# A feed-forward stage on one chunk counter: tap work on VectorE, rounding on GpSimd and ScalarE, half-words as TensorE weights

## Chip, core and metric

The kernel runs on one core of one Trainium2 chip. The metric is the device time of one execution in microseconds (us). TensorE (PE in the rows, PEld its weight loads), VectorE (DVE), ScalarE (ACT) and GpSimd (POOL) each work through a queue of their own in order and meet only at semaphores.

## The reference, cut to what matters

64 sequences of 128 tokens with 256 features pass four residual layers: attention, a quantised feed-forward (the stage changed here), attention again, and a mixture of experts. The feed-forward layer, on a normalised input:

```
act_quant(x): scale = 127 / max|x| over the last axis; round(x * scale) / scale
h = bit_linear(x, w1)             # act_quant(x) times ternary weights, 256 -> 1024
h = depthwise_conv1d(h, conv_w, conv_b)   # three taps along the 128 tokens
h = silu(h)
return bit_linear(h, w2)          # act_quant(h) times ternary weights, 1024 -> 256
```

Rounding is done by adding and subtracting a large float. The second act_quant needs the maximum over all 1024 hidden features of a token before any of them can be rounded.

## The kernel before

`bitnet_stage` takes the tokens in 16 groups of 512 (4 sequences) and the hidden features in 8 chunks of 128, so there are 128 chunks of 128 x 512 numbers. Each engine has its own program, written out without loops. It is a double loop: step j, and inside it c from 0 to 7. At each (j, c) an engine does its part of chunk c of group j-1 and of chunks that lie fixed numbers of slots behind. I call one such (j, c) a slot.

One chunk goes through: first product on TensorE into PSUM (`b_hid`, L942); on ScalarE the centre tap with bias into `b_hidden` (L1120) and the left tap into `b_shifted` (L1123); on VectorE the right tap added to `b_hidden` (L1011); on GpSimd `b_shifted` added (L1161); SiLU on ScalarE two slots later (L1103); transposes on TensorE (L964) and the maximum on VectorE (L1026) three slots later. When all 8 chunks of a group have their maximum, the token scales are made, spread and copied (L1034 to L1039, L991, L1143). 13 slots behind, GpSimd multiplies the chunk by the scales (L1168), 14 behind VectorE rounds it into `b_ints` (L1018), and TensorE takes the second product from it (L955). VectorE adds the result to x (L1061) and takes statistics (L1087).

In between, the input of the group after next is prepared, once in 8 slots: ScalarE centres it (L1110), VectorE finds its scales (L1043 to L1054), ScalarE scales it (L1130), VectorE rounds it (L1083), ScalarE scales it back (L1135), TensorE turns it in two halves (L975), and of each half ScalarE copies the high part (L1147) and VectorE the low part (L1091).

Of the kernel before, what the change touches and what calls it, by code (L numbers as in the profile page):

```python
# [17 lines left out]
F16 = mybir.dt.float16  # L18
I32 = mybir.dt.int32
U32 = mybir.dt.uint32  # L20
ALU = mybir.AluOpType
# [36 lines left out]
MAGIC = 12582912.0  # L58

# [811 lines left out]
def bitnet_stage(nc, io, m):  # L871

    lag, head = 4, 4
    with ExitStack() as ctx:
# [6 lines left out]
        def bank(name, dt=F32):  # L893
# [3 lines left out]
        hid, magic = [bank("hid0"), bank("hid1")], bank("magic")  # L897
# [9 lines left out]
        shifted = sb("shifted", [P, 2, GW])  # L907
        hidden = sb("hidden", [P, 2, HC, GW])
        chunk_peaks = sb("chunk_peaks", [P, HC, GT])
        scales = sb("scales", [P, 2, GW])  # L910
        ints = sb("ints", [P, HC, GW], F16)

        (cent_ok, in_ok, scaled_ok, xint_ok, xs_ok, x_turn, hi_ok, lo_ok, hid_ok, tap_r, tap_l, conv_ok, hidden_ok,
         peak_turn, peak_ok, mid_ok, back_ok, spread_ok, scales_ok, mult_ok, ints_ok, half_ok, fin_ok) = (sem(n) for n in (
             "cent_ok", "in_ok", "scaled_ok", "xint_ok", "xs_ok", "x_turn", "hi_ok", "lo_ok", "hid_ok", "tap_r", "tap_l", "conv_ok",
             "hidden_ok", "peak_turn", "peak_ok", "mid_ok", "back_ok", "spread_ok", "scales_ok", "mult_ok", "ints_ok", "half_ok", "fin_ok"))
        IN, MID = 5, 3
        deviation, level_ok = deviation_signals(sem, "deviation"), sem("level_ok")

        def chunk_behind(j, c, slots):
            back, n = divmod(c - slots, HC)
            return j - 1 + back, 1 - back, n

        with nc.Block() as block:
# [7 lines left out]
            def _(pe):  # L934
                def first_product(t, u, c):
                    if c == 0:
                        reach(pe, lo_ok, 2 * t + 2)

                    reach(pe, tap_r, t * HC + (c - 1))
                    for d in range(DC):  # L940
                        for part in range(2):
                            last = nc.tensor.matmul(hid[c % 2][:, :], w1t[:, d, c * P:(c + 1) * P],  # L942
                                                    x_turned[:, u % 2, d, part, :, :].rearrange("p t k -> p (t k)"),
                                                    start=(d == 0 and part == 0), stop=(d == DC - 1 and part == 1))
                    last.then_inc(hid_ok, 1)

                def second_product(t, half):

                    reach(pe, ints_ok, t * HC + (half + 1) * HC // 2)
                    if half == 0:  # L950
                        reach(pe, fin_ok, t)
                    for c in range(half * HC // 2, (half + 1) * HC // 2):
                        for k in range(GT):

                            last = nc.tensor.matmul(out[k // 2][:, (k % 2) * D:(k % 2 + 1) * D], ints[:, c, k * P:(k + 1) * P], w2t[:, c, :],  # L955
                                                    start=(c == 0 and k % 2 == 0), stop=(c == HC - 1), skip_group_check=True)
                    last.then_inc(half_ok, 1)

                def turn_hidden(t, u, c):

                    reach(pe, hidden_ok, t * HC + (c + 1))
                    reach(pe, peak_ok, t * HC + (c - 1))
                    for k in range(GT):
                        last = nc.tensor.transpose(peaks[c % 2][:, k * P:(k + 1) * P], hidden[:, u % 2, c, k * P:(k + 1) * P], m.ident32[:, :])  # L964
                    last.then_inc(peak_turn, 1)

                def turn_input(j, d):

                    if d == 0:
                        reach(pe, xs_ok, j + 1)  # L970
                        if inside(j - 2, GROUPS):
                            reach(pe, scales_ok, j - 1)
                    reach(pe, lo_ok, 2 * j + d)
# [4 lines left out]
                def step(j, u):  # L978
                    for c in range(HC):
                        if inside(j - 1, GROUPS):  # L980
                            first_product(j - 1, u - 1, c)
                        t, back, n = chunk_behind(j, c, 3)
                        if inside(t, GROUPS):
                            turn_hidden(t, u - back, n)
                        if c in (3, 7) and inside(j - 3, GROUPS):
                            second_product(j - 3, c // 4)
                        if c == 4 and inside(j - 2, GROUPS):
                            reach(pe, mid_ok, (j - 2) * MID + MID)
                            reach(pe, lo_ok, 2 * (min(j, GROUPS) if isinstance(j, int) else j))
                            for k in range(GT):  # L990
                                last = nc.tensor.matmul(x_ps[:, k * P:(k + 1) * P], scale_mid[:, k:k + 1].broadcast_to([P, P]),  # L991
                                                        m.ident32[:, :], start=True, stop=True)
                            last.then_inc(spread_ok, 1)
                        if c in (5, 6) and inside(j, GROUPS):
                            turn_input(j, c - 5)

                write_steps(step, 2, GROUPS, lag)

            @block.vector
            def _(dve):  # L1000
                nc.vector.memset(magic[:, 1:2], 1.0 / 127.0).then_inc(level_ok, 1)
                nc.vector.memset(magic[:, 0:1], MAGIC).then_inc(level_ok, 1)

                deviation_chain(nc, dve, m, deviation, -0.5)
                dve.wait_ge(level_ok, 2)

                def convolve(t, u, c):

                    reach(dve, tap_l, t * HC + (c + 1))
                    dst = hidden[:, u % 2, c, :].rearrange("p (t k) -> p t k", k=P)[:, :, 0:P - 1]  # L1010
                    nc.vector.scalar_tensor_tensor(out=dst, in0=hid[c % 2][:, :].rearrange("p (t k) -> p t k", k=P)[:, :, 1:P],  # L1011
                                                   scalar=taps[:, c, 2:3], in1=dst, op0=ALU.mult, op1=ALU.add).then_inc(tap_r, 1)

                def round_hidden(t, u, n):
                    reach(dve, mult_ok, t * HC + (n + 1))
                    if n % (HC // 2) == 0:
                        reach(dve, half_ok, 2 * t - 1 + 2 * n // HC)
                    nc.vector.scalar_tensor_tensor(out=ints[:, n, :], in0=hidden[:, u % 2, n, :], scalar=MAGIC,  # L1018
                                                   in1=magic[:, 0:1].broadcast_to([P, GW]), op0=ALU.add, op1=ALU.subtract).then_inc(ints_ok, 1)

                def largest(t, u, c):

                    reach(dve, peak_turn, t * HC + (c + 1))
                    if c == 0:
                        reach(dve, mid_ok, t * MID)
                    nc.vector.tensor_reduce(chunk_peaks[:, c, :], peaks[c % 2][:, :].rearrange("p (t k) -> p t k", k=P), AX.X, ALU.max,  # L1026
                                            apply_absolute_value=True).then_inc(peak_ok, 1)

                def token_scales(t, u):
# [6 lines left out]
                    nc.vector.scalar_tensor_tensor(out=peak_mid[:], in0=peak_mid[:], scalar=1e-5, in1=magic[:, 1:2].broadcast_to([P, GT]),  # L1036
# [4 lines left out]
                def input_scales(j):  # L1041
                    reach(dve, cent_ok, j + 1)
                    nc.vector.tensor_reduce(peak_in[:], centred[:], AX.X, ALU.max, apply_absolute_value=True).then_inc(in_ok, 1)  # L1043
                    reach(dve, in_ok, j * IN + 1)
                    nc.vector.tensor_tensor(peak_in[:], peak_in[:], m.rstd[:, j, :], ALU.mult).then_inc(in_ok, 1)
                    reach(dve, in_ok, j * IN + 2)
                    nc.vector.scalar_tensor_tensor(out=peak_in[:], in0=peak_in[:], scalar=1e-5, in1=magic[:, 1:2].broadcast_to([P, GT]),
                                                   op0=ALU.max, op1=ALU.mult).then_inc(in_ok, 1)
                    reach(dve, in_ok, j * IN + 3)
                    nc.vector.reciprocal(scale_in[:], peak_in[:]).then_inc(in_ok, 1)  # L1050
                    reach(dve, xs_ok, j)
                    nc.vector.tensor_tensor(back_in[:], peak_in[:], in_back[:, 0:1].broadcast_to([P, GT]), ALU.mult)
                    reach(dve, in_ok, j * IN + 4)
                    nc.vector.tensor_tensor(scale_in[:], scale_in[:], m.rstd[:, j, :], ALU.mult).then_inc(in_ok, 1)  # L1054

                def finish(t, u):
                    reach(dve, half_ok, 2 * t + 2)
                    reach(dve, back_ok, t + 1)
                    for k in range(GT):
                        x = m.x[:, t * GT + k, :]  # L1060
                        last = nc.vector.scalar_tensor_tensor(out=x, in0=out[k // 2][:, (k % 2) * D:(k % 2 + 1) * D],  # L1061
                                                              scalar=back_mid[:, u % 2, k:k + 1], in1=x, op0=ALU.mult, op1=ALU.add)
                    last.then_inc(fin_ok, 1)

                def step(j, u):
                    for c in range(HC):
                        if inside(j - 1, GROUPS):
                            convolve(j - 1, u - 1, c)
                        t, back, n = chunk_behind(j, c, 14)
                        if inside(t, GROUPS):  # L1070
                            round_hidden(t, u - back, n)
                        t, back, n = chunk_behind(j, c, 3)
                        if inside(t, GROUPS):
                            largest(t, u - back, n)
# [683 lines left out]
```

## Time and profile before

| | us |
|---|---|
| three runs | 1648.96, 1650.88, 1654.89 |
| median | 1650.88 |
| profiled execution, first to last instruction (its span) | 1650.3 |
| feed-forward stage in it, from its first instructions to the last statistics | 346 to 796 |
| right tap of chunk 0, chunk 15, chunk 127 | 365.40, 409.44, 765.43 |

The profile gives the span of its execution and no other time of it. It lies 0.6 us under the median of the runs.

### The profile page before, as it was taken

To read this page: it belongs to the slowest core of one execution; us is meant where nothing else is said; L and a number is where in the kernel's file an instruction comes from. 1 tells how busy PE (TensorE), PEld (TensorE's weight loads), DVE (VectorE), ACT (ScalarE), POOL (GpSimd) and SP (SyncE) were. 2 spreads that over 40 slices of the span, in tenths; PEclk is the share of its full clock that TensorE was granted. 3 is DMA by queue.
4 is the path that set the end of the run, shared out by engine and by line. 5 is a ranking of instruction groups with operands and counts; after the bars stand their busy time and mean duration, and the time that the engine had idled before them with its cause. 6 is when DMAs were issued, how large, how long until landed. Compare 5 with 4: busy or idle time off the path is not lost. (4 is left out here: it accounts for less than half of the span.)

```text
span 1650.3 us, 46085 instructions
## 1 busy us (share of the span) xinstructions
PE 1314.9 (80%) x16924; PEld 967.9 (59%) x16924; DVE 1356.3 (82%) x2826; ACT 1220.5 (74%) x2099; POOL 892.7 (54%) x1075
## 2 busy tenths in 40 slices
PE   1699999946676676666599999999996962999997
PEld 0577777723444444444367676767765851888785
DVE  7799999946888888888589999999982782888885
ACT  1699999969878787784388888888875740666664
POOL 1365655515777777778233443443421475666665
PEclk9999999979999999998699999999996665999999
DMA  9400000063000000000000000000000122233321
GB/s 312 148 4 3 4 3 4 3 195 106 1 1 1 1 1 1 1 1 1 19 3 3 3 3 3 23 22 22 22 3 1 47 95 96 87 97 102 99 75 28
DMA packets 64217, 67.87 MB, mean 41 GB/s; under 512 B 14091, under 2 KB 59663, under 8 KB 64016
## 3 DMA queue, kind: packets, MB, share of 16 engines
q1 hardware_dynamic: 54208, 47.96, 9.9%
q0 software_dynamic: 7440, 17.06, 2.9%
q8 instruction: 144, 2.36, 0.6%
q10 hardware_dynamic: 2368, 0.02, 0.1%
q14 instruction: 57, 0.47, 0.1%
HBM read 35.14 MB, written 32.88 MB: 41 GB/s over the span
## 5 line engine op out<-in xcount | busy, mean ns | idle before, releaser
L776 ACT ACTIVATE a_exp<-a_score_t 128x1024 f32<-128x1024 f32 x256 | 263.4, 1029 | 29.5 <-PE a_score_t L567 28.8
L1161 POOL TENSOR_TENSOR b_hidden<-b_hidden,b_shifted 128x508 f32<-128x508 f32 x128 | 161.6, 1262 | 115.7 <-DVE b_hidden L1011 115.7
L841 POOL TENSOR_TENSOR a_split<-ctx,a_split 128x256 f16<-128x256 f32 x64 | 42.9, 671 | 263.2 <-ACT a_split L795 263.2
L1168 POOL TENSOR_TENSOR b_hidden<-b_hidden,b_scales 128x512 f32<-128x512 f32 x128 | 168.1, 1317 | 2.3 <-ACT b_scales L1143 2.3
L698 DVE TENSOR_REDUCE a_neg_max<-a_score 128x8 f16<-128x1024 f32 x128 | 156.0, 1219 | 2.4 <-PE a_score L552 1.9
L942 PE MATMUL b_hid<-b_x_turned,w1t 128*128 128x512 f16 x512 | 135.5, 389 | 26.9 <-DVE b_hidden L1011 23.6
L695 DVE TENSOR_REDUCE a_maxes<-a_score 128x8 f32<-128x1024 f32 x128 | 155.4, 1214 | 0.5 <-PE a_score L552 0.4
L1351 PE MATMUL e_bank<-e_wt,e_turned 128*128 x1092 | 153.8, 275 | 0.8
L1011 DVE SCALAR_TENSOR_TENSOR b_hidden<-b_hid,taps,b_hidden 128x508 f32<-128x508 f32 x128 | 94.8, 741 | 49.3 <-ACT b_shifted L1123 49.3
L807 ACT ACTIVATE a_k_turned<-a_turn 128x1024 f16<-128x1024 f16 x128 | 130.9, 1022 | 5.6 <-PE a_turn L602 5.6
L964 PE MATMUL b_peaks<-ident,b_hidden 128*128 128x128 f32 x512 | 82.8, 285 | 57.6 <-ACT b_hidden L1103 49.2
L1681 POOL DMA_INDIRECT out<-e_page x91 | 90.4, 993 | 69.6 <-issue 48.8
L964 PEld LDWEIGHTS b_peaks<-ident,b_hidden 128*128 128x128 f32 x512 | 58.8, 143 | 106.7 <-ACT b_hidden L1103 84.2
L1351 PEld LDWEIGHTS e_bank<-e_wt,e_turned 128*128 128x128 f16 x1092 | 100.0, 97 | 32.9 <-issue 13.5
L863 POOL TENSOR_TENSOR x<-x,a_mixed 128x256 f32<-128x256 f32 (+1 forms) x128 | 93.2, 728 | 36.9 <-DVE a_mixed L711 36.9
L552 PE MATMUL a_score<-a_k_turned,a_q_turned 64*128 64x128 f16 x2048 | 103.5, 222 | 7.9 <-DVE a_neg_max L698 2.1
L1120 ACT ACTIVATE b_hidden<-b_hid,conv_b,taps 128x512 f32<-128x512 f32 x128 | 98.8, 772 | 14.3 <-PE b_hid L942 14.3
L567 PE MATMUL a_score_t<-a_q_turned,a_k_turned 64*128 64x128 f16 x2048 | 101.2, 219 | 7.1 <-ACT a_exp L776 2.6
L1671 POOL DMA_INDIRECT e_rows<-x,e_index x64 | 67.5, 1054 | 66.4 <-DVE e_index L1485 47.8
L602 PE MATMUL a_turn<-ident,a_k_stack 128*128 128x128 f16 x1024 | 81.6, 224 | 25.9 <-POOL a_k_stack L845 25.5
L1018 DVE SCALAR_TENSOR_TENSOR b_ints<-b_hidden,b_magic 128x512 f16<-128x512 f32 x128 | 86.9, 681 | 17.7 <-POOL b_hidden L1168 17.7
L743 DVE COPY a_q_turned<-a_turn 128x1024 f16<-128x1024 f16 x128 | 87.3, 682 | 7.0 <-PE a_turn L602 6.9
(245 smaller groups left out, 3805.7 us busy)
## 6 DMA issues: line engine op xcount, KB each, us to landing
e_rows<-blank SPq DMA_DIRECT2D x1, 12012.0 KB, 38.7
e_page<-e_rows SPq DMA_DIRECT2D x91, 132.0 KB, 2.1
x<-in_x SPq DMA_DIRECT2D x3, 2048.0 KB, 18.6
ctx<-in_ctx SPq DMA_DIRECT2D x1, 4096.0 KB, 26.9
a_q_turned<-a_neg_max_t SPq DMA_DIRECT2D x256, 2.0 KB
ctx<-in_ctx SPq DMA_DIRECT2D x1, 3072.0 KB, 16.5
a_exp<-in_L_ffn_w SPq DMA_DIRECT2D x2, 1024.0 KB, 9.7
x<-in_x SPq DMA_DIRECT2D x1, 1536.0 KB, 16.1
```

Source lines behind the costliest of these rows:

```text
L552: last = nc.tensor.matmul(score[:, column(half, k)], q_turned[r:r + SLOT, u % 4, h // 2, :], k_turned[r:r + SLOT, u % 4, h // 2, :], start ...
L567: last = nc.tensor.matmul(score_t[:, column(half, k)], k_turned[r:r + SLOT, u % 4, h // 2, :], q_turned[r:r + SLOT, u % 4, h // 2, :], sta ...
L695: nc.vector.tensor_reduce(maxes[:, p * PAIRS:(p + 1) * PAIRS], score[:, :].rearrange("p (h k) -> p h k", k=P), AX.X, ALU.max).then_inc(max ...
L698: nc.vector.tensor_reduce(largest(u)[:, p, :, :], score[:, :].rearrange("p (r k n) -> p r k n", r=2, n=P), AX.X, ALU.max).then_inc(max_ok, 1)
L776: nc.scalar.activation(exp32[:, u % 2, 2 * p:2 * p + 2, :], score_t[:, :].rearrange("p (g n) -> p g n", g=2), ACT.Exp, scale=DH ** -0.5 / ...
L807: nc.scalar.activation(k_turned[:, (u - TL) % 4, :, :], k_bank[:, :].rearrange("p (n k) -> p n k", k=P), ACT.Copy).then_inc(k_copied, 1)
L942: last = nc.tensor.matmul(hid[c % 2][:, :], w1t[:, d, c * P:(c + 1) * P], x_turned[:, u % 2, d, part, :, :].rearrange("p t k -> p (t k)"), ...
L964: last = nc.tensor.transpose(peaks[c % 2][:, k * P:(k + 1) * P], hidden[:, u % 2, c, k * P:(k + 1) * P], m.ident32[:, :])
L1120: nc.scalar.activation(hidden[:, (u - 1) % 2, c, :], src[:, :], ACT.Identity, scale=taps[:, c, 1:2], bias=conv_b[:, c:c + 1])
L1161: nc.gpsimd.tensor_tensor(dst, dst, shifted[:, c % 2, :].rearrange("p (t k) -> p t k", k=P)[:, :, 0:P - 1], ALU.add).then_inc(conv_ok, 1)
L1168: nc.gpsimd.tensor_tensor(h, h, scales[:, (u - back) % 2, :], ALU.mult).then_inc(mult_ok, 1)
L1351: last = nc.tensor.matmul(both_ps[g % 2][:, k * D:(k + 1) * D], turned[:, g % 2, part, d, :], wt[wpart][d][:, bass.ds(chosen[k], D)], star ...
```

## The change

The double loop becomes one slot counter s. `LEAD` = 12 slots of input work lie ahead of chunk 0 (there were 8), and a chunk n is met by each engine at s = 12 + n + a lag. The lags: SiLU 2, transposes 3, maximum 4, GpSimd's multiplication 14, rounding 15, second product 17, 19, 21, 23 for two chunks each.

- Chunks with even c: ScalarE makes only the centre tap; VectorE adds the left and then the right tap from PSUM. Chunks with odd c: as before, with `shifted` on ScalarE and the addition on GpSimd.
- The rounding of the scaled hidden values leaves VectorE. It is one addition of a constant in place in `hidden`, on GpSimd for even c and on ScalarE for odd c. The constant puts the integer, plus 1152, as an f16 number into the low half of the f32 word. TensorE reads that half (`rounded`, every second f16) as the weights of the second product. Two products per group with minus 1152 times the column sums of `w2t` take the offset out; the sums are made once at the start of the stage.
- `hidden` becomes a ring of 20 chunks and `ints` goes.

```diff
+LEAD = 12
+RING = 20
+SHIFTED = (1, 3, 5, 7)
+POOL_ROUNDS = (0, 2, 4, 6)
...
+        def chunk_at(s, lag):
+            n = s - LEAD - lag
+            return n if 0 <= n < chunks else None
...
+                pe.wait_ge(level_ok, 4)
+                for c in range(HC):
+                    last = nc.tensor.matmul(out[0][0:1, 0:D], ones16[:, :], w2t[:, c, :], start=(c == 0), stop=(c == HC - 1))
...
+                                                    rounded[:, (t * HC + c) % RING, k * P:(k + 1) * P], w2t[:, c, :],
...
+                dve.wait_ge(sums_made, 1)
+                nc.vector.tensor_copy(sums[:], out[0][0:1, None, 0:D].broadcast_to([1, 2, D])).then_inc(sums_ok, 1)
...
+                    if c in SHIFTED:
+                        reach(dve, shift_ok, shifts(n + 1))
+                    else:
+                        reach(dve, centre_ok, n + 1)
+                        nc.vector.scalar_tensor_tensor(out=dst[:, :, 1:P], in0=src[:, :, 0:P - 1], scalar=taps[:, c, 0:1], in1=dst[:, :, 1:P],
+                                                       op0=ALU.mult, op1=ALU.add).then_inc(tap_l, 1)
+                        reach(dve, tap_l, n + 1 - shifts(n + 1))
+                    nc.vector.scalar_tensor_tensor(out=dst[:, :, 0:P - 1], in0=src[:, :, 1:P], scalar=taps[:, c, 2:3], in1=dst[:, :, 0:P - 1],
+                                                   op0=ALU.mult, op1=ALU.add).then_inc(tap_r, 1)
...
+                def round_hidden(n):
+
+                    reach(act, mult_ok, n + 1)
+                    nc.scalar.activation(hidden[:, n % RING, :], hidden[:, n % RING, :], ACT.Copy, bias=ROUND).then_inc(ints_ok, 1)
...
+                    n = chunk_at(s, 15)
+                    if n is not None and n % HC not in POOL_ROUNDS:
+                        round_hidden(n)
...
+                def add_left(n):
+                    reach(pool, tap_r, n + 1)
...
+                    n = chunk_at(s, 0)
+                    if n is not None and n % HC in SHIFTED:
+                        add_left(n)
+                    n = chunk_at(s, 14)
+                    if n is not None:
+                        scale_hidden(n)
+                    n = chunk_at(s, 15)
+                    if n is not None and n % HC in POOL_ROUNDS:
+                        round_hidden(n)
```

GpSimd's queue in the middle of the stage, two slots of before and then two of the changed kernel (there L1243 is the addition of `b_shifted`, L1238 the multiplication, L1250 the rounding):

```order
L1161 TENSOR_TENSOR b_hidden<-b_hidden,b_shifted 128x4x127
L1168 TENSOR_TENSOR b_hidden<-b_hidden,b_scales 128x512
L1161 TENSOR_TENSOR b_hidden<-b_hidden,b_shifted 128x4x127
L1168 TENSOR_TENSOR b_hidden<-b_hidden,b_scales 128x512
L1161 TENSOR_TENSOR b_hidden<-b_hidden,b_shifted 128x4x127
```

```order
L1243 TENSOR_TENSOR b_hidden<-b_hidden,b_shifted 128x4x127
L1238 TENSOR_TENSOR b_hidden<-b_hidden,b_scales 128x512
L1250 TENSOR_SCALAR b_hidden<-b_hidden 128x512
L1238 TENSOR_TENSOR b_hidden<-b_hidden,b_scales 128x512
L1243 TENSOR_TENSOR b_hidden<-b_hidden,b_shifted 128x4x127
```

Every second addition has made way for a rounding, and the multiplication of an odd chunk still stands right behind an addition.

ScalarE's queue in the changed kernel, from the slot of chunk c = 7 over c = 0 to c = 1 (L1181 the centre tap, L1185 `shifted`, L1189 SiLU, L1202 the rounding, L1167 the input scaled back):

```order
L1181 ACTIVATE b_hidden<-b_hid,conv_b,taps 128x512
L1185 ACTIVATE b_shifted<-b_hid,taps 128x512
L1189 ACTIVATE b_hidden<-b_hidden 128x512
L1181 ACTIVATE b_hidden<-b_hid,conv_b,taps 128x512
L1189 ACTIVATE b_hidden<-b_hidden 128x512
L1202 ACTIVATE b_hidden<-b_hidden 128x512
L1167 ACTIVATE b_centred<-b_centred,b_back_in 128x256 x4
L1181 ACTIVATE b_hidden<-b_hid,conv_b,taps 128x512
L1185 ACTIVATE b_shifted<-b_hid,taps 128x512
```

A rounding, which waits for GpSimd's multiplication, now stands in every even slot ahead of that slot's input work and of the next odd chunk's two taps.

ScalarE's queue at the start of the stage, of before and then of the changed kernel (L1110 and L1153 centre the input, L1161 scales it):

```order
L1147 ACTIVATE b_x_turned<-b_turn 128x512 x2
L1110 ACTIVATE b_centred<-x,mean 128x256 x4
L1120 ACTIVATE b_hidden<-b_hid,conv_b,taps 128x512
L1123 ACTIVATE b_shifted<-b_hid,taps 128x512
L1120 ACTIVATE b_hidden<-b_hid,conv_b,taps 128x512
```

```order
L1174 ACTIVATE b_x_turned<-b_turn 128x512 x2
L1153 ACTIVATE b_centred<-x,mean 128x256 x4
L1161 ACTIVATE b_centred<-b_centred,b_scale_in 128x256 x4
L1181 ACTIVATE b_hidden<-b_hid,conv_b,taps 128x512
L1167 ACTIVATE b_centred<-b_centred,b_back_in 128x256 x4
```

The scaling of group 1's input now stands ahead of chunk 0's centre tap.

## Rows read from the trace of the kernel before

**Rows 1.** First line of the profile's page.

```profile
span 1650.3 us, 46085 instructions
```

**Rows 2.** Busy time by engine over ten whole groups: window, its length, us (instructions).

```profile
439.43:699.06 259.63, 178.25 (x1120) 113.82 (x1120) 225.93 (x442) 209.71 (x400) 203.12 (x161) 0.99 0.00 1
```

**Rows 3.** Groups of instructions in that window: busy us, mean ns, idle before, releaser.

```profile
L1130 ACT ACTIVATE b_centred<-b_centred,b_scale_in 128x256 f32<-128x256 f32 x40 | 17.1, 497 | 34.4 <-DVE b_scale_in L1054 34.4
...
L1011 DVE SCALAR_TENSOR_TENSOR b_hidden<-b_hid,taps,b_hidden 128x508 f32<-128x508 f32 x80 | 59.2, 740 | 24.0 <-ACT b_shifted L1123 24.0
...
L1168 POOL TENSOR_TENSOR b_hidden<-b_hidden,b_scales 128x512 f32<-128x512 f32 x80 | 106.2, 1328 | 0.0
...
L964 PEld LDWEIGHTS b_peaks<-ident,b_hidden 128*128 128x128 f32 x320 | 36.7, 143 | 64.9 <-ACT b_hidden L1103 51.4 <-issue 8.1
L955 PEld LDWEIGHTS b_out<-w2t,b_ints 128*128 128x128 f16 x320 | 32.2, 101 | 4.4
```

**Rows 4.** Timeline of one chunk through the engines: start us, duration us, instruction.

```profile
641.03 0.77 ACT L1120 ACTIVATE b_hidden<-b_hid,conv_b,taps 128x512 f32<-128x512 f32 x1
641.69 0.68 ACT L1123 ACTIVATE b_shifted<-b_hid,taps 128x512 f32<-128x512 f32 x1
...
642.41 0.75 DVE L1011 SCALAR_TENSOR_TENSOR b_hidden<-b_hid,taps,b_hidden 128x508 f32<-128x508 f32 x1 [1.41 <-ACT b_shifted L1123]
...
643.30 1.26 POOL L1161 TENSOR_TENSOR b_hidden<-b_hidden,b_shifted 128x508 f32<-128x508 f32 x1 [0.86 <-DVE b_hidden L1011]
...
644.51 1.28 POOL L1168 TENSOR_TENSOR b_hidden<-b_hidden,b_scales 128x512 f32<-128x512 f32 x1
```

**Rows 5.** Timeline, a multiplication and the rounding that waited for it.

```profile
757.00 1.27 POOL L1168 TENSOR_TENSOR b_hidden<-b_hidden,b_scales 128x512 f32<-128x512 f32 x1
...
758.31 0.69 DVE L1018 SCALAR_TENSOR_TENSOR b_ints<-b_hidden,b_magic 128x512 f16<-128x512 f32 x1 [0.82 <-POOL b_hidden L1168]
```

**Rows 6.** Timeline of ScalarE around one piece of input work.

```profile
629.88 1.71 ACT L1135 ACTIVATE b_centred<-b_centred,b_back_in 128x256 f32<-128x256 f32 x4 [0.31 <-DVE b_centred L1083]
...
631.49 0.57 ACT L1143 ACTIVATE b_scales<-b_turn 128x512 f32<-128x512 f32 x1
...
631.97 0.76 ACT L1120 ACTIVATE b_hidden<-b_hid,conv_b,taps 128x512 f32<-128x512 f32 x1
```

**Rows 7.** Timeline, VectorE's input rounding beside a multiplication on GpSimd.

```profile
628.99 0.85 DVE L1083 TENSOR_SCALAR b_centred<-b_centred 128x1024 f32<-128x1024 f32 x1
...
629.25 1.73 POOL L1168 TENSOR_TENSOR b_hidden<-b_hidden,b_scales 128x512 f32<-128x512 f32 x1
```

**Rows 8.** Timeline, statistics and the two parts of the turned input.

```profile
632.22 1.40 DVE L1087 BATCH_NORM_STATS2 stats<-x 128x6 f32<-128x256 f32 x4
...
633.72 0.59 ACT L1147 ACTIVATE b_x_turned<-b_turn 128x512 f16<-128x512 f32 x1
...
635.38 0.68 DVE L1091 TENSOR_TENSOR b_x_turned<-b_turn,b_x_turned 128x512 f16<-128x512 f32 x1
```

**Rows 9.** Timeline, the right taps of chunks 0, 15 and 127, and the last statistics.

```profile
365.40 0.75 DVE L1011 SCALAR_TENSOR_TENSOR b_hidden<-b_hid,taps,b_hidden 128x508 f32<-128x508 f32 x1 [3.37 <-ACT b_shifted L1123]
...
409.44 0.75 DVE L1011 SCALAR_TENSOR_TENSOR b_hidden<-b_hid,taps,b_hidden 128x508 f32<-128x508 f32 x1 [1.13 <-ACT b_shifted L1123]
...
765.43 0.74 DVE L1011 SCALAR_TENSOR_TENSOR b_hidden<-b_hid,taps,b_hidden 128x508 f32<-128x508 f32 x1
...
794.14 1.40 DVE L1087 BATCH_NORM_STATS2 stats<-x 128x6 f32<-128x256 f32 x4
```

**Rows 10.** Timeline at the stage's start and end, and one line of groups.

```profile
350.75 1.22 DVE L1043 TENSOR_REDUCE b_peak_in<-b_centred 128x4 f32<-128x1024 f32 x1 [1.16 <-ACT b_centred L1110]
...
767.83 7.40 POOL L1168 TENSOR_TENSOR b_hidden<-b_hidden,b_scales 128x512 f32<-128x512 f32 x6
...
788.81 3.60 PE L955 MATMUL b_out<-w2t,b_ints 128*128 128x256 f16 x16 [1.03 <-DVE b_ints L1018]
...
L181 POOL CAST ident<-ident 128x128 f16<-128x128 f32 x1 | 0.3, 289 | 0.1
```

More of the change, by code:

```diff
@@ L871, in bitnet_stage @@
 def bitnet_stage(nc, io, m):
-    lag, head = 4, 4
+    chunks = GROUPS * HC
+    slots = LEAD + chunks + 27
     with ExitStack() as ctx:
@@ L951, in second_product @@
                         reach(pe, fin_ok, t)
-                    for c in range(half * HC // 2, (half + 1) * HC // 2):
+                        reach(pe, sums_ok, 1)
+                        for b in out:
+                            nc.tensor.matmul(b[:, :], offset[:, :], sums[:].rearrange("p a d -> p (a d)"), start=True, stop=False, skip_group_check=True)
+                    for c in (2 * q, 2 * q + 1):
                         for k in range(GT):
-                            last = nc.tensor.matmul(out[k // 2][:, (k % 2) * D:(k % 2 + 1) * D], ints[:, c, k * P:(k + 1) * P], w2t[:, c, :],
-                                                    start=(c == 0 and k % 2 == 0), stop=(c == HC - 1), skip_group_check=True)
@@ L976, in turn_input @@
                     last.then_inc(x_turn, 1)
[L978 to L995, printed above, removed]
@@ new lines, in _ @@
+                for s in range(slots):
+                    n = chunk_at(s, 0)
+                    if n is not None:
+                        first_product(n)
+                    n = chunk_at(s, 3)
+                    if n is not None:
+                        turn_hidden(n)
+                    for q in range(HC // 2):
+                        t = group_at(s, 17 + 2 * q)
+                        if t is not None:
+                            second_product(t, q)
+                    t = group_at(s, 12)
+                    if t is not None:
+                        spread_scales(t)
+                    for d in range(DC):
+                        t = group_at(s, d - 6)
+                        if t is not None:
+                            turn_input(t, d)
@@ L1094, in _, with take_stats @@
-                write_steps(step, 2, GROUPS, lag)
+                def take_stats(t):
+                    reach(dve, fin_ok, t + 1)
+                    for k in range(GT):
+                        nc.vector.bn_stats(m.stats[:, t * GT + k, :], m.x[:, t * GT + k, :])
+                for s in range(slots):
+                    n = chunk_at(s, 0)
+                    if n is not None:
+                        convolve(n)
+                    n = chunk_at(s, 4)
+                    if n is not None:
+                        largest(n)
+                    t = group_at(s, 11)
+                    if t is not None:
+                        token_scales(t)
+                    t = group_at(s, -11)
+                    if t is not None:
+                        input_scales(t)
+                    t = group_at(s, -9)
+                    if t is not None:
+                        round_input(t)
+                    for d in range(DC):
+                        t = group_at(s, d - 6)
+                        if t is not None:
+                            low_input(t, d)
+                    t = group_at(s, 24)
+                    if t is not None:
+                        finish(t)
+                    t = group_at(s, 26)
+                    if t is not None:
+                        take_stats(t)
```

320 lines of the change are left out of this document (168 added, 152 removed).

## The prediction

> **What bounds the kernel now.** I read the page first for the span [rows 1], then the busy time of ten whole groups from the middle of the feed-forward stage [rows 2]: they take 259.63 us, 25.96 per group of eight chunks, and no engine is full in them. VectorE is busy 22.59 us per group (87%), ScalarE 20.97, GpSimd 20.31, TensorE 17.83. So the time is set by waits between engines, and the groups of instructions say which [rows 3]: ScalarE stands still 3.44 us per group (34.4 in ten) in front of L1130, for the input's scales from VectorE, and VectorE 2.40 us in front of its tap L1011, for ScalarE. The timeline then shows what one handover costs [rows 4], and from these I build the new order.
>
> **What the change moves, engine by engine.** VectorE loses eight roundings per group (0.68 each, from the 0.69 in [rows 5]) and gains four left taps (0.74, the same form as L1011 [rows 3]): 22.59 - 5.44 + 2.96 = 20.1 us. ScalarE gives four `shifted` (0.68 [rows 4]) for four roundings, each a one-input copy of 512 numbers: L1143 is one, 0.57 long, with the next instruction 0.48 after its start [rows 6]. The operand is in the other memory here, so I keep 0.48, with 0.66 (the centre tap) as the upper bound and 0.40 (a quarter of L1135's 1.61) as the lower. ScalarE's total hardly moves. GpSimd gives four additions (1.26) for four roundings X. No row has X: below it lies 0.29, a cast of 128 numbers [rows 10], above it 1.27, a two-input operation on 512 [rows 5]. Four casts are 1.16, less a fixed part that is paid once; I take 0.85, of which 0.80 to the next start. The Trainium skill ("GPSIMD Engine Reference", § 4.1 Engine selection) rates one-input work at about line rate and two-input work twice as slow as VectorE. By that, as an estimate, 512 numbers at 1.2 GHz are 0.43 us, and the drain below would be 3 us shorter; no row here shows it. TensorE's weight loads of the second product read every second half-word; nearest are 0.101 us for dense f16 and 0.143 for f32 [rows 3], so 32 x 0.04 = 1.3 us per group more at most by these rows, plus two products for the offset (about 0.5). TensorE then works 19.6 us of a longer group, so I cost it at nothing while no load takes over 0.3 us.
>
> **The new loop.** Totals alone would promise a faster kernel. The order does not. A rounding on ScalarE (odd chunks) stands in an even slot, behind the multiplication that GpSimd issues in the odd slot before; that multiplication stands behind the addition of the left tap of that slot's chunk; that addition waits for VectorE's right tap; that tap for ScalarE's `shifted`. And ScalarE's queue is in order: behind the waiting rounding stand the slot's input work and the next odd chunk's centre tap and `shifted`. So one lap of this chain runs in every two slots, and nothing in it can run ahead:
>
> - `shifted` start to VectorE's tap start: 641.69 to 642.41, 0.72 [rows 4];
> - tap to GpSimd's addition: 642.41 to 643.30, 0.89 [rows 4];
> - addition to multiplication: 643.30 to 644.51, 1.21 [rows 4];
> - multiplication to the released rounding: 757.00 to 758.31, 1.31 [rows 5];
> - the rounding on ScalarE: 0.48;
> - centre tap to `shifted`: 641.03 to 641.69, 0.66 [rows 4].
>
> Together 5.27 us for two chunks. On top lies the input work behind the rounding: centring, scaling and scaling back, each 1.61 (629.88 to 631.49), and the first high part, 0.48 (631.49 to 631.97, same form) [rows 6]. They use the four even slots of a group. Before, ScalarE had no wait for GpSimd's multiplication; VectorE did its rounding.
>
> Two smaller things lie on the lap. VectorE's input rounding and GpSimd hold each other up: beside L1083 a multiplication took 1.73 where others take 1.27 [rows 7, 5], 0.46 more. In the new order L1083 comes two instructions after the tap of c = 7, so its conflict falls on the addition or the multiplication of the lap. The Trainium skill ("SBUF — State Buffer", section Terms) calls the ports that the two share an exclusive lock, held for a whole instruction. By that alone the loss would be all of L1083 that is left, up to 0.85, and the sum 5 us higher; the row's 0.46 decides. Second: in the slot of c = 2 VectorE must wait for the high part (behind the rounding) to make the low part, and only then takes the statistics ahead of c = 3's tap. From one tap to the next that is 0.89 + 1.21 + 1.31 + 0.48 + 0.59 + 0.68 + 1.40 [rows 4, 5, 8] = 6.56 against 5.75 by the lap; neighbours overlap a little, so I take 0.7 more.
>
> **The sum** is made against the profiled execution, 1650.3 us [rows 1], which is 0.6 under the median. From chunk 15's right tap (the first rounding on ScalarE follows it) to chunk 127's there are 112 chunks, 56 laps: 56 x 5.27 = 295.1. Input work in their even slots: 13 times scaling back, 12 centring, 12 scaling, 37 x 1.61 = 59.6, and 13 x 0.48 = 6.2. Lock 13 x 0.46 = 6.0. Statistics 12 x 0.7 = 8.4. Together 375.3. Before it was 765.43 - 409.44 = 356.0 [rows 9], so +19.3. A middle group would take 4 x 5.27 + 3 x 1.61 + 0.48 + 0.46 + 0.7 = 27.55 instead of 25.96.
>
> Start: the column sums are eight products, half of the sixteen that took 3.60 at the stage's end [rows 10], 1.8 us, and a copy of 512 (0.68); 1.16 of it VectorE waited there anyway [rows 10], so +1.3. Then the scaling of group 1's input, which was after chunk 0, stands ahead of its centre tap: it needs VectorE's scales (1.22 and small steps) and 1.61 on ScalarE, while VectorE stood 3.37 there [rows 9]. Bounds 0 and 3.4; I take 2.3, nearer to the long chain since it runs from engine to engine. Start: +3.6.
>
> Chunks 0 to 15 took 44.0 us [rows 9]. No rounding stands in ScalarE's queue there yet. If VectorE's own work set the pace (20.1 per group less results and statistics, about 17), they would take 32; with today's waits 44. ScalarE still waits for the input's scales and rounding there, so I take 39.5: -4.5.
>
> Drain: before, 794.14 + 1.40 - 765.43 = 30.1 us from chunk 127's tap to the end [rows 9]. After: 0.89 + 1.21, then 15 multiplications (7.40 / 6 = 1.23 each [rows 10]) and 8 roundings (0.80) in one queue, 18.5 + 6.4, then eight products 1.8, results and statistics about 3.1: 31.9, +1.8 (with X from 0.29 to 1.27: -2.7 to +5.2).
>
> Sum: 19.3 + 3.6 - 4.5 + 1.8 = 20.2; 1650.3 + 20.2 = 1670.5.
>
> **Rivals.** (a) The wait does not bind and the engine totals rule, chance 0.09. For it: VectorE's total falls, and ScalarE's 3.44 us wait shrinks because c = 5 has one tap ahead of the input's scales. Then a group is 20.1 plus about 1 us of waits, 14 groups are 295 against 356, and with the edges (+0.9) the time is 1590. It decides if the multiplication of an odd chunk is done before the addition in front of it: the lap loses 2.1 us and a group 8.4, below VectorE's 21. Against it: both queues run in order, and the addition is in front. (b) The lap binds without lock and statistics, chance 0.15: 56 x 5.27 + 65.8 = 360.9, +4.9 and edges: 1656, down to 1648 if the first chunks run at VectorE's pace. (c) Half-word loads bind TensorE, 0.03: at 0.6 us more per load a group takes 37, 14 x 9.5 = +133, 1783; it starts at 0.3 us more, and the f32 row with its 0.143 speaks against it. (d) No difference, 0.05: each lap 0.36 us shorter than its rows. My forecast, 1670.5 give or take the small terms, has 0.68.
>
> **How the numbers follow.** A difference under 0.3% (5 us) can hardly be told from none here. Slower: 0.68, 0.03 and about 0.09 of (b), 0.80. Same: 0.05 and the rest of (b), 0.11. Faster: 0.09. The range leaves out (a) and (c) and a piece of (b). Its low end, 1652, is (b) with a gain in the first chunks; its high end, 1688, adds X at 1.27 (+3.4), a rounding of 0.66 (56 x 0.18 = +10) and the lock at 0.85 (+5).
>
> **What would show it.** The rounding on ScalarE waits for the multiplication on GpSimd, about 1.8 us a lap and near 100 us in all, and is the largest wait of that engine; L1130's wait is nearly gone. The input's maximum (L1043) returns every 27.5 us. VectorE's busy time in a middle group falls to about 20 us and its idle time grows past 7. The multiplication or addition beside the input rounding is 1.7 long. Chunk 127's tap lies 18 to 19 us later than 765.4. If ScalarE's rounding hardly waits, or groups come every 22 us, the loop is wrong; if TensorE is busy over 25 us in a group, (c) is right.

## The result, and the profile after

The changed kernel takes 1706.27 us (median of four runs, 1703.60 to 1709.67), the kernel before 1652.89 beside it: ratio 1.0323, 95% interval 1.0302 to 1.0344. It is slower, as forecast, but by 53.4 us in place of 20.2, and the time lies outside the range of 1652 to 1688. The profiled execution of it has a span of 1703.7 us.

First the terms of the sum. The taps of chunks 0, 15 and 127 and the last statistics, from the changed kernel's timeline of VectorE (start, duration, engine, line, operation; L1053 is the left tap, L1056 the right one), which answer to [rows 9]:

```profile
366.36 0.74 DVE L1053 SCALAR_TENSOR_TENSOR b_hidden<-b_hid,taps,b_hidden 128x508 f32<-128x508 f32 x1
367.14 0.75 DVE L1056 SCALAR_TENSOR_TENSOR b_hidden<-b_hid,taps,b_hidden 128x508 f32<-128x508 f32 x1
...
408.43 0.75 DVE L1056 SCALAR_TENSOR_TENSOR b_hidden<-b_hid,taps,b_hidden 128x508 f32<-128x508 f32 x1 [0.97 <-ACT b_shifted L1185]
...
809.24 0.75 DVE L1056 SCALAR_TENSOR_TENSOR b_hidden<-b_hid,taps,b_hidden 128x508 f32<-128x508 f32 x1 [0.95 <-ACT b_shifted L1185]
...
845.13 1.41 DVE L1116 BATCH_NORM_STATS2 stats<-x 128x6 f32<-128x256 f32 x4
```

The stage began 2.63 us earlier in this execution (ScalarE's table load at its start, 344.51 against 347.14), so the start is taken from there.

| part | before | after | difference | forecast |
|---|---|---|---|---|
| stage start to right tap of chunk 0 | 18.26 | 22.63 | +4.4 | +3.6 |
| chunk 0 to 15 | 44.04 | 41.29 | -2.75 | -4.5 |
| chunk 15 to 127 | 355.99 | 400.81 | +44.8 | +19.3 |
| chunk 127 to the end of the statistics | 30.1 | 37.3 | +7.2 | +1.8 |

So 25.5 of the 33 us that the forecast lacks lie in the middle, and 5.4 in the drain. In the middle, the stretches between two starts of the input's maximum (L1082) are one group each. Eleven of them average 29.18 us; four, with the busy time of PE, PEld, DVE, ACT and POOL and then the granted clock (compare [rows 2], where ten take 259.63):

```profile
430.73:459.78 29.05, 19.41 (x114) 12.09 (x114) 21.88 (x42) 21.06 (x41) 21.18 (x17) 0.94 0.00 1
459.78:487.33 27.55, 17.93 (x114) 11.22 (x114) 21.79 (x41) 21.27 (x41) 21.20 (x17) 1.00 0.00 1
544.48:574.46 29.98, 20.79 (x114) 13.14 (x114) 21.88 (x42) 21.09 (x41) 21.18 (x17) 0.89 0.00 1
661.04:692.67 31.63, 23.76 (x114) 14.47 (x114) 21.88 (x41) 21.16 (x41) 21.18 (x17) 0.78 0.00 1
```

The one group at full clock takes 27.55 us, the forecast's own number; the others are longer the lower the clock. That 27.55 is the predicted loop and not chance: from `shifted` to `shifted` its laps take 7.29, 5.74, 7.53 and 6.99 us, as they do below in the kernel where that loop is alone. Before, eight of the ten groups of [rows 2] have full clock and take 25.7 us, the two others 27.05 at 0.94. The waits of eight groups (459.78 to 692.67: engine, waiting tile and line, releaser, then total, times, longest) name what the forecast has not:

```profile
...
POOL b_hidden L1243 <- DVE b_hidden L1056: 65.1, 33, 4.2
PE b_peaks L992 <- DVE b_chunk_peaks L1065: 59.5, 40, 3.2
ACT b_hidden L1181 <- PE b_hid L965: 38.9, 27, 4.2
DVE b_hidden L1056 <- ACT b_shifted L1185: 29.8, 24, 2.2
DVE b_hidden L1053 <- ACT b_hidden L1181: 25.5, 13, 4.1
ACT b_hidden L1202 <- POOL b_hidden L1238: 18.3, 20, 1.0
...
PE b_out L978 <- DVE x L1109: 8.5, 8, 1.1
```

TensorE's transposes (L992) wait 59.5 us for VectorE's maximum (L1065), and behind them in TensorE's queue stands the next first product (L965), for which ScalarE's centre tap waits 38.9. ScalarE's rounding (L1202) waits 18.3, where I had put the largest wait. One such lap, from the same kernel's timeline:

```profile
661.74 1.03 PE L965 MATMUL b_hid<-b_x_turned,w1t 128*128 128x512 f16 x4
...
663.68 0.74 DVE L1053 SCALAR_TENSOR_TENSOR b_hidden<-b_hid,taps,b_hidden 128x508 f32<-128x508 f32 x1
...
664.45 0.75 DVE L1056 SCALAR_TENSOR_TENSOR b_hidden<-b_hid,taps,b_hidden 128x508 f32<-128x508 f32 x1
...
665.12 0.68 DVE L1065 TENSOR_REDUCE b_chunk_peaks<-b_peaks 128x4 f32<-128x512 f32 x1
...
665.95 1.09 PE L992 MATMUL b_peaks<-ident,b_hidden 128*128 128x128 f32 x4 [3.18 <-DVE b_chunk_peaks L1065]
...
666.83 1.92 PE L982 MATMUL b_out<-w2t,b_hidden 128*128 128x256 f16 x8
...
668.53 1.91 PE L965 MATMUL b_hid<-b_x_turned,w1t 128*128 128x512 f16 x4
...
670.48 0.78 ACT L1181 ACTIVATE b_hidden<-b_hid,conv_b,taps 128x512 f32<-128x512 f32 x1 [3.23 <-PE b_hid L965]
```

The maximum stands behind both taps of its slot on VectorE, and the taps here behind the input's maximum and its small steps (661.04 to 663.76). TensorE is idle for 3.18 us; then eight second products take 1.92 and four first products 1.91, where four take 1.03 at 661.74. The clock in 2 us steps of the same stretch:

```profile
662.00:664.00 2.00, 0.76 (x4) 0.15 (x2) 1.90 (x7) 0.96 (x3) 2.00 (x2) 1.00 0.00 0
664.00:666.00 2.00, 0.06 (x1) 0.09 (x2) 1.76 (x3) 2.00 (x5) 1.78 (x2) 0.71 0.00 0
666.00:668.00 2.00, 2.00 (x10) 1.63 (x11) 1.23 (x2) 1.26 (x3) 0.40 (x1) 0.50 0.00 0
668.00:670.00 2.00, 2.00 (x8) 0.99 (x7) 1.41 (x2) 0.00 (x0) 2.00 (x2) 0.50 0.00 0
670.00:672.00 2.00, 2.00 (x9) 1.24 (x8) 0.71 (x1) 1.52 (x3) 2.00 (x3) 0.58 0.00 0
672.00:674.00 2.00, 0.84 (x6) 0.42 (x4) 1.96 (x5) 2.00 (x6) 1.23 (x1) 1.00 0.00 0
```

TensorE was nearly idle from 664 to 666, then it runs at 0.50 (1.2 of 2.4 GHz) for over 4 us, while ScalarE waits for it. The wait by itself does not tell when the clock falls: the group at full clock has one of 3.19 us in the same place (its L992 at 464.69), and its clock stayed at 1.00.

One more row, of the page of the changed kernel, is a term of the forecast (GpSimd's rounding, X):

```profile
L1250 POOL TENSOR_SCALAR b_hidden<-b_hidden 128x512 f32<-128x512 f32 x64 | 95.2, 1488 | 0.0
```

### The profile page after: what moved, and what is told of

Read it like the earlier page. It is cut to its first block and busy times, and to the rows that moved or that the text cites. A ratio compares the mean times of both kernels' runs of the same rounds, so it can differ in the third digit from the quotient of the medians.

```text
span 1703.7 us, 46032 instructions
## 1 busy us (share of the span) xinstructions
PE 1350.4 (79%) x16964; PEld 983.7 (58%) x16964; DVE 1341.0 (79%) x2765; ACT 1223.0 (72%) x2099; POOL 905.6 (53%) x1075
## 5 line engine op out<-in xcount | busy, mean ns | idle before, releaser
L992 PE MATMUL b_peaks<-ident,b_hidden 128*128 128x128 f32 x512 | 87.5, 298 | 114.1 <-DVE b_chunk_peaks L1065 113.6
L1238 POOL TENSOR_TENSOR b_hidden<-b_hidden,b_scales 128x512 f32<-128x512 f32 x128 | 168.1, 1315 | 0.0
L1243 POOL TENSOR_TENSOR b_hidden<-b_hidden,b_shifted 128x508 f32<-128x508 f32 x64 | 80.8, 1262 | 160.6 <-DVE b_hidden L1056 160.5
L992 PEld LDWEIGHTS b_peaks<-ident,b_hidden 128*128 128x128 f32 x512 | 62.2, 153 | 170.6 <-issue 137.9
L965 PE MATMUL b_hid<-b_x_turned,w1t 128*128 128x512 f16 x512 | 149.3, 420 | 4.7 <-DVE b_hidden L1056 3.3
L1181 ACT ACTIVATE b_hidden<-b_hid,conv_b,taps 128x512 f32<-128x512 f32 x128 | 98.6, 771 | 74.0 <-PE b_hid L965 73.7
L1056 DVE SCALAR_TENSOR_TENSOR b_hidden<-b_hid,taps,b_hidden 128x508 f32<-128x508 f32 x128 | 95.4, 745 | 62.0 <-ACT b_shifted L1185 59.7
L608 PE MATMUL a_turn<-ident,a_k_stack 128*128 128x128 f16 x1024 | 80.3, 222 | 25.9 <-POOL a_k_stack L851 25.5
L1250 POOL TENSOR_SCALAR b_hidden<-b_hidden 128x512 f32<-128x512 f32 x64 | 95.2, 1488 | 0.0
```

The source lines that it names most:

```text
L992: last = nc.tensor.transpose(peaks[n % 2][:, k * P:(k + 1) * P], hidden[:, n % RING, k * P:(k + 1) * P], m.ident32[:, :])
L1181: nc.scalar.activation(hidden[:, n % RING, :], hid[c % 2][:, :], ACT.Identity, scale=taps[:, c, 1:2], bias=conv_b[:, c:c + 1]).then_inc(ce ...
L1238: nc.gpsimd.tensor_tensor(h, h, scales[:, t % 2, :], ALU.mult).then_inc(mult_ok, 1)
```

## The experiments: three orders, one by one, in pairs and together

Three things in the changed kernel's order can each hold the middle. **L**: the lap of the prediction, ScalarE's rounding behind GpSimd's multiplication behind its addition. **M**: the maximum moved from lag 3 to lag 4 while `peaks` has two banks, so that the transposes of chunk n-3 wait for the maximum of n-5, in VectorE's slot just before. **F**: the second product's first quarter at lag 17 needs the results of the group before (L1109, at lag 24, which is one slot before it), where before its first half came three slots behind them. Each has an edit that takes it away and leaves all the work in:

```diff
 removes M: on VectorE, behind the token scales
-n = chunk_at(s, 4)
+n = chunk_at(s, 3)
 if n is not None:
     largest(n)
 removes F: on TensorE
-t = group_at(s, 17 + 2 * q)
+t = group_at(s, (19, 20, 21, 23)[q])
 removes L: on GpSimd, scale_hidden(n) of lag 14 ahead of add_left(n) of lag 0
```

M away:

> Changed kernel with VectorE's maximum of a chunk three slots behind instead of four, and the token scales ahead of it in their slot. Theory M (TensorE's in-order queue: the transposes of chunk n-3 wait for the maximum of chunk n-5, which now stands behind the taps of the slot before, and the next first product stands behind the transposes): TensorE's 59.5 us of waits for the maximum in eight groups go to a few us, a middle group goes from 29.1 to about 27.5 us, the time to about 1684. Theory L (the predicted loop: ScalarE's rounding behind GpSimd's multiplication and addition sets the pace): no gain beyond 5 us, about 1705. Theory F (the second product waits for the results of the group before): no gain, about 1705.

F away:

> Changed kernel with the four quarters of the second product at lags 19, 20, 21, 23 instead of 17, 19, 21, 23, so that three slots instead of one lie between VectorE's results of a group and the next group's first quarter. Theory F: TensorE's wait of 1.06 us per group for the results goes, and what stood behind it comes earlier: 15 groups times 1 to 1.5 us, about 1686. Theories M and L: under 5 us, about 1704.

L away:

> Changed kernel with GpSimd's multiplication ahead of the addition in each slot, so that ScalarE's rounding no longer waits behind an addition that waits for VectorE's tap. Theory L: the 18.3 us of waits of the rounding in eight groups vanish and each lap of two slots loses up to 2.1 us; the time falls by 20 us or more, under 1686. Theory M and F: the rounding was not what ScalarE waited for last in most slots (38.9 us for the first product against 18.3), so under 8 us, about 1700.

All three away:

> The three edits together: maximum at lag 3, second product at 19, 20, 21, 23, multiplication first. If the three waits are all that stands between the changed kernel and its engine totals, VectorE's 21.8 busy us and about 1 to 2 of waits give 23.5 us a group, 14 groups times 5.6 less than now: about 1628, faster than the kernel before (1652). If a further loop binds (GpSimd's 1.49 us rounding, or VectorE's and ScalarE's input steps), it stays at 1650 to 1685.

M and L away, so that F is left alone:

> Maximum at lag 3 and multiplication first; the early second product stays. Theory that each of the three waits binds by itself: the product's wait for the results of the group before is left, 1 to 4 us in each of 14 groups, so 1645 to 1685 us. Rival, that the loop of rounding and multiplication and the maximum were the whole loss: 1631 us like the version with all three, give or take 5.

F and L away, M left alone:

> Later second product and multiplication first; the maximum stays at lag 4. Theory that each wait binds by itself: the transposes go on waiting for the maximum (44.7 us in 200 with the multiplication alone moved), 1650 to 1680 us. Rival, that the transposes were late only because the two other waits delayed VectorE: 1631 us, and their wait for the maximum under 10 us in 200.

M and F away, L left alone:

> Maximum at lag 3 and later second product; the multiplication stays behind the addition, so that the lap of the prediction is alone. The prediction's sum for the lap without the rest: a group of 27.5 us, 1670 us (1660 to 1685). Rival, that the lap never bound by itself and only showed beside the two others: 1631 to 1645 us, a group near 24.

Measured, with the length of a middle group at the granted clock in its trace:

| left in | us | ratio to before, 95% | a group, us (clock) |
|---|---|---|---|
| L, M, F (the change) | 1706.27 | 1.0323 (1.0302 to 1.0344) | 27.55 (1.00) to 31.63 (0.78) |
| L, F | 1714.33 | 1.0376 (1.0346 to 1.0406) | 29.02 (0.94) to 30.64 (0.83) |
| L, M | 1690.35 | 1.0239 (1.0210 to 1.0268) | 27.55 (0.94) to 28.66 (0.88) |
| M, F | 1683.83 | 1.0205 (1.0179 to 1.0231) | 26.14 (1.00) to 28.7 (0.88) |
| F | 1697.38 | 1.0253 (1.0229 to 1.0276) | 28.35 (0.88) or 29.70 to 29.85 (0.83) |
| M | 1652.82 | 0.9992 (0.9981 to 1.0004) | 24.24 (1.00), 25.2 to 25.8 (0.93) |
| L | 1683.78 | 1.0182 (1.0165 to 1.0199) | 27.54 (0.94), once 29.27 (0.83) |
| none | 1631.30 | 0.9880 (0.9858 to 0.9903) | 23.9 to 24.1 (0.93) |

One by one the edits give +8, -16 and -22 us (a sum of -30), together -75: with one wait gone, the others hold the loop, and no single wait is the piece that my forecast lacked. The +8 lies outside all three of its expectations. The edit that removes L does one thing more: VectorE's L1084 then stands beside GpSimd's rounding and no longer beside its multiplication, and takes 0.18 us in place of 0.83, so up to 0.65 us a group of what it gives may be that. F alone came out 12 us above its expectation, M alone at the low end of its own, L alone inside it. L alone is the loop that I costed, and its group is as long as I said. ScalarE's rounding waits 46.2 us in eight groups there and is that engine's largest wait. Of the kernel with L alone, two groups and then one lap:

```profile
456.79:484.32 27.53, 19.21 (x115) 12.51 (x115) 21.82 (x41) 21.05 (x41) 21.20 (x17) 0.94 0.00 1
484.32:511.86 27.54, 19.20 (x115) 12.52 (x115) 21.82 (x41) 21.05 (x41) 21.20 (x17) 0.94 0.00 1
```

```profile
469.11 0.67 ACT L1185 ACTIVATE b_shifted<-b_hid,taps 128x512 f32<-128x512 f32 x1
469.81 0.75 DVE L1056 SCALAR_TENSOR_TENSOR b_hidden<-b_hid,taps,b_hidden 128x508 f32<-128x508 f32 x1 [1.04 <-ACT b_shifted L1185]
...
470.64 1.27 POOL L1243 TENSOR_TENSOR b_hidden<-b_hidden,b_shifted 128x508 f32<-128x508 f32 x1 [1.66 <-DVE b_hidden L1056]
...
471.87 1.27 POOL L1238 TENSOR_TENSOR b_hidden<-b_hidden,b_scales 128x512 f32<-128x512 f32 x1
...
473.17 0.63 ACT L1202 ACTIVATE b_hidden<-b_hidden 128x512 f32<-128x512 f32 x1 [1.68 <-POOL b_hidden L1238]
```

The steps are 0.70, 0.83, 1.23 and 1.30 us, and the laps of this group take 7.29, 5.73, 7.52 and 7.00. The group stays the same although the clock is not full in it (0.94): TensorE has slack there, but not for the one group at 0.83, which takes 29.27. From chunk 15's tap to chunk 127's this kernel takes 378.6 us (forecast 375.3), that with M and F but no L 374.8, the changed one 400.8, that with none 327.6.

F alone costs more than L. Of the kernel with F alone, 4 us on its timeline:

```profile
549.14 0.60 PE L992 MATMUL b_peaks<-ident,b_hidden 128*128 128x128 f32 x4
...
551.25 0.68 DVE L1065 TENSOR_REDUCE b_chunk_peaks<-b_peaks 128x4 f32<-128x512 f32 x1
...
551.84 1.65 DVE L1109 SCALAR_TENSOR_TENSOR x<-b_out,b_back_mid,x 128x256 f32<-128x256 f32 x4
...
553.75 1.01 PE L978 MATMUL b_out<-b_sums,b_offset 1*128 1x512 f16 x2 [4.00 <-DVE x L1109]
```

The results stand behind a slot's taps and maximum on VectorE, TensorE's products for the next group wait 4.00 us for them, and so does the first product queued behind. M alone costs little at full clock (24.24 in place of 23.9). With M or F left the group varies with the clock. That the maximum at lag 3 makes F worse (F alone 28.35 to 29.85, M and F 26.14 to 28.7) I had not expected, and why is not settled.

**The clock by itself.** Products that nobody reads, to keep TensorE busy, in the changed kernel and in the one with none of the three:

```diff
+for k in range(3):
+    nc.tensor.matmul(level[:, :], w1t[:, 0, 0:P], w1t[:, 0, 0:512], start=True, stop=True)
 turn_hidden(n)
```

> The changed kernel with three more products per chunk on TensorE (128x512, into a bank that nobody reads) ahead of the transposes' wait: work added, nothing taken away; VectorE's constant moves to the other memory to free the bank. Theory that TensorE's idle time in front of the maximum lowers its granted clock and that the slow transposes and products after it lengthen the group: with less idle time the clock in a middle group rises from 0.78 to 0.94 to near 1.00 and the groups fall to the 27.55 us that the one group at full clock took, 1685 us (1678 to 1695). Rival, that the clock only follows the waits and costs nothing: groups as before or longer by what the added products take, 1706 to 1730 us.

> The version with all three orders moved, with the same added products. Its groups take 23.9 to 24.1 us at a clock of 0.93, with one slow spell of about 4 us in each. By the theory of the clock the spell goes and a group takes 23 to 23.7 us, 1618 to 1628 us. Rival: the products stand in TensorE's queue ahead of work that is not late, 8 x 0.65 = 5.2 us more per group on an engine busy 19.1 of 24, and the time rises to 1640 us or more.

Measured: 1709.96 us (ratio 1.0335, 1.0304 to 1.0366) and 1646.92 (0.9961, 0.9948 to 0.9973). In the first the clock did not rise: eleven groups lie at 0.89 to 0.94 and 28.89 to 30.34 us, so the run says nothing on what full clock would give there. In the second it rose, and the group is 1 us longer all the same (with the filler, eleven such groups):

```profile
454.38:479.32 24.94, 22.33 (x140) 13.98 (x139) 22.01 (x42) 20.95 (x40) 21.23 (x17) 1.00 0.00 1
```

But the products are not all that changed. To free a bank for them, a constant of VectorE's moved out of PSUM into a tile beside the others (`small`). The four-column operation that reads it, in eleven middle groups, first in the version with none of the three and then with the filler:

```profile
L1075 DVE SCALAR_TENSOR_TENSOR b_peak_mid<-b_peak_mid,b_level 128x4 f32<-128x4 f32 x11 | 1.7, 158 | 0.4
```

```profile
L1078 DVE SCALAR_TENSOR_TENSOR b_peak_mid<-b_peak_mid,b_small 128x4 f32<-128x4 f32 x11 | 13.4, 1218 | 0.4
```

That is 1.06 us more per group, as much as the group grew by (24.94 against 23.9), and in both kernels it runs beside GpSimd's addition. In the first of the two runs this operation and its twin for the input take 0.49 and 0.54 us in place of 0.16. So both times came out where the rival put them, but its cause, products ahead of work that something waits for, is not shown: neither run prices the products or the clock by itself. The slow clock's share in the changed kernel stays an observation from its own groups: 27.55 us at 1.00, 29.18 on average, and 1.63 x 14 groups = 23 us of the 25.5 missed in the middle. These are not added to the 22 us that M and F cost beside L (1706.27 against 1683.78): they are mostly the same microseconds, since L alone holds 27.54 at a clock of 0.94.

**GpSimd's rounding** as a sum of two tensors, with a tile of the constant:

```diff
-nc.gpsimd.tensor_scalar(h, h, ROUND, None, ALU.add).then_inc(pints_ok, 1)
+nc.gpsimd.tensor_tensor(h, h, rounder[:, :], ALU.add).then_inc(pints_ok, 1)
```

> The changed kernel with GpSimd's rounding written as the sum of two tensors (a tile of the constant) in place of an immediate: 1.27 us in place of 1.49, by the two-input rows. If GpSimd only waits in the loop: 8 x 0.22 = 1.8 us less, from the drain alone, 1704 us. If its rounding stands in the loop: 60 x 0.22 = 13 us less, 1693 us. Rival, that a second operand costs GpSimd more there: slower than 1706 us.

Measured: 1719.70 us (ratio 1.0411, 1.0384 to 1.0439). The rounding did get shorter, 1.272 us in place of 1.488, and the kernel 13 us slower: neither theory, and the rival's cause is not it either. What changed is on VectorE: one of its small input operations runs beside this rounding in both kernels. The same four-column multiplication, from 500 to 700 us, first in the changed kernel and then here:

```profile
L1091 DVE TENSOR_TENSOR b_back_in<-b_peak_in,in_back 128x4 f32<-128x4 f32 x7 | 1.8, 253 | 0.0
```

```profile
L1093 DVE TENSOR_TENSOR b_back_in<-b_peak_in,in_back 128x4 f32<-128x4 f32 x6 | 5.4, 900 | 0.0
```

Beside the rounding with an immediate it takes 0.253 us, beside the sum of two tensors 0.900. That is 0.65 us more per group ahead of VectorE's next taps, 9 of the 13 us in 14 groups; its groups take 29.5 to 31.25 us. That the one brings about the other is argued, not tried.

**The drain and a faster version.** With none of the three left, the rounding of the last two groups goes to ScalarE:

```diff
-if n is not None and n % HC not in POOL_ROUNDS:
+if n is not None and (n % HC not in POOL_ROUNDS or n >= chunks - 2 * HC):
     round_hidden(n)
```

> The version with all three orders moved, with the rounding of the last two groups on ScalarE alone, so that GpSimd only multiplies after the last tap. The drain's term of the prediction, re-sized with the 1.49 us that GpSimd's rounding took: eight roundings leave GpSimd's queue, 8 x 1.49 = 11.9 us less at most, 1620 us (1618 to 1625). Rival, that ScalarE's rounding or the second product is what comes last there: 1627 to 1632 us.

Measured: 1623.35 us (0.9823, 0.9799 to 0.9846). From chunk 127's tap to the end of the statistics it takes 27.5 us in place of 37.7, of which the whole kernel keeps 8.0 (1631.30 to 1623.35); where the rest went was not followed up. GpSimd's queue there, with its rounding and then without:

```profile
761.21 1.48 POOL L1250 TENSOR_SCALAR b_hidden<-b_hidden 128x512 f32<-128x512 f32 x1
762.66 2.48 POOL L1238 TENSOR_TENSOR b_hidden<-b_hidden,b_scales 128x512 f32<-128x512 f32 x2
```

```profile
749.48 9.86 POOL L1239 TENSOR_TENSOR b_hidden<-b_hidden,b_scales 128x512 f32<-128x512 f32 x8 [0.91 <-ACT b_scales L1198]
```

Two chunks took 3.9 us (1.45 to the rounding's successor, 2.46 for two multiplications) and now take 2.5.

Then the transposes one slot later, the maximum back at lag 4 (so that the transposes don't wait for the SiLU):

```diff
-n = chunk_at(s, 3)
+n = chunk_at(s, 4)
 if n is not None:
     turn_hidden(n)
```

> A try for a faster version: multiplication first, later second product, rounding of the last two groups on ScalarE, and the transposes one slot later (lag 4) with the maximum left in that slot's place (lag 4), so that both of the two banks get a slot more and the transposes no longer wait for the SiLU of the slot before (21.3 us in 200 in the version with all three moved). If that wait was on the path, 1 to 2 us per group less: 1600 to 1615 us. Rival, that the wait moves to the maximum on VectorE, which then stands behind the transposes: 1623 us or slower.

Measured: 1618.80 us (0.9805, 0.9791 to 0.9819), the fastest median, between the two expectations. Its interval meets that of the version before it, so the last step alone is not shown to gain. TensorE has full clock now, but a group goes only from 23.9 to 23.78 us, so the wait for the SiLU was hardly on the path:

```profile
522.26:546.05 23.79, 17.60 (x116) 11.52 (x115) 20.93 (x41) 20.85 (x41) 21.24 (x17) 1.00 0.00 1
```

## Why the prediction was wrong

- **The lap** was right in mechanism and size: 27.55 us a group forecast, 27.54 where it is alone, 27.55 in the changed kernel's one group at full clock. Two steps missed and cancel: tap to addition 0.83 (0.89 taken), the rounding 0.53 to the next start (0.48 taken). Taking the lap away alone gives 22 us.
- **The step that failed** is the cost of TensorE: "TensorE then works 19.6 us of a longer group, so I cost it at nothing". Its busy time is as said (19.98 on average), but its queue is in order like ScalarE's, and two waits in it had lost their slack through new lags (M, F). I traced ScalarE's and GpSimd's queues and not TensorE's, though the list of lags has both. With M and F taken away the kernel takes 1683.78 us, inside the range. Those waits form a second loop of 26.1 us at full clock and 28.5 at 0.88; beside the lap it makes the middle 400.8 us in place of 378.6, and ScalarE's largest wait is for the first product, not for the rounding, which I had named as the sign.
- **The clock** was not in the sum at all: the rows of before show it near full in the middle, and I kept that for a TensorE that would now stand still for up to 3 us at a time.
- **X** was mis-sized: 0.85 taken, bounds 0.29 to 1.27, measured 1.488, above the upper bound. In the sum it stands only in the drain: 8 x 0.64 = 5.1 of the 5.4 us missed there, and taking all eight out of the queue gave 10.1 back there. The Trainium skill ("GPSIMD Engine Reference", § 4.1 Engine selection) puts one-input work at about line rate and two-input work at about twice VectorE's time. Here the one-input addition of 512 numbers takes 1.488 us and the two-input one 1.272, so the trace disagrees.
- **First chunks**: -2.75 in place of -4.5. **Start**: both terms were somewhat small. The column sums delay the first product by 1.6 (1.3 taken), and the input's scaling the centre tap behind it by 2.6 (2.3 taken); the right tap comes 4.4 later.
- **The lock**: beside VectorE's input rounding (L1097) a multiplication takes 1.72, 0.45 more than its 1.27 (0.46 was taken). The Trainium skill ("SBUF — State Buffer", Terms) has the shared ports held for a whole instruction. The rows come near it: at 668.03 the rounding on VectorE has 0.83 us of GpSimd's addition before it and takes 0.69 longer than its 0.69 alone, and the multiplication at 668.82 has 0.59 us of that rounding before it and takes 0.45 longer.
- **VectorE** was put at 20.1 us of work per group and has 21.85. About 1.1 of that is its input rounding (1.38, where L1083 took 0.85) and L1084 beside GpSimd's multiplication (0.83, where L1045 took 0.30).
- **Rivals.** Engine totals (a) need what the three edits give: then the group is 23.9 us, still above the 21 us of the busiest engine, so 1590 was not reached. Lap without lock and statistics (b): with L alone, both are on the lap. From the multiplication to the rounding 1.75 us pass beside the input rounding where 1.30 pass elsewhere, and from `shifted` to the tap 1.39 behind the statistics where 0.70 pass elsewhere. Half-word loads (c): a load of the second product takes 0.106 us, as much as a dense load of the first product in the same trace; they cost nothing that can be seen.

## What to carry to other kernels

When an order changes, write down for every wait of every engine, TensorE's too, on which slot of which engine it now rests and how many slots and buffers lie between; an engine with 30% idle time is in the loop if its queue waits for the engine that waits for it. Undo suspected waits together before judging them one by one: here the three single steps sum up to 30 us and all at once gave 75. A loop that goes through TensorE should be costed at the lower clock too, if it will make TensorE wait.

## What the runs showed of the hardware

- An f32 addition of an immediate to 128x512 numbers on GpSimd takes 1.488 us, longer than the sum of two such tensors (1.272).
- After a wait of 3.18 us TensorE's granted clock was 0.50 for over 4 us, and four products of 512 columns took 1.91 us in place of 1.03. After one of 3.19 us in another group it stayed at 1.00.
- Reading every second f16 of a row as weights costs TensorE nothing that can be seen: 0.106 us a load, the same as for dense f16 in that trace.
- Four-column operations of two tensors on VectorE took 0.83 to 0.90 us beside a two-tensor operation on GpSimd, and 0.13 to 0.25 beside GpSimd's addition of an immediate.
- A four-column operation on VectorE beside GpSimd's addition took 0.158 us with its constant in PSUM, and 1.218 with the constant moved to a tile beside its other input.
